# A fused recurrence, convolution and gated attention layer: other router matmuls, another GpSimd order, and a convolution shared by two engines

## What was changed

The logits become 16 fp16 products: weights are 32 router columns (16 high, 16 low parts, scaled), the moving side is 128 columns of h's high or low part, and the chunks go to four groups of 32 PSUM partitions. ScalarE copies that 128x128 result to SBUF, and one fp32 matmul with a folding vector adds it up to 128x16. The products stand behind q, the fold behind k. The sign sums move from before the first half of v to behind it, and VectorE makes the signs after q's rotation. GpSimd rotates k before it writes the route matrix. In the convolution ScalarE makes the current tap (8 activations), VectorE adds the past tap with 8 fused multiply-adds (before: four products and one sum on VectorE), and silu and the splitting of h go by halves.

```diff
...
@@ -397,8 +402,6 @@
             def step(i, slot, main, nxt, nxt2, prev, prev2):
                 n, p = i + 1, i - 1
                 if main:
-                    if not opening(i):
-                        route_logits(i)
                     unit_ready(i, UQ)
                     bank_free(i, 0, prev2)
                     after(pe, s_hlo, 2 * i + 1)
@@ -408,18 +411,21 @@
                 if prev:
                     gate_max_turn(p)
                 if main:
+                    if not opening(i):
+                        route_products(i)
                     unit_ready(i, UK)
                     bank_free(i, 1, prev2)
                     project(ps_g[1], h_hi, h_lo, UK, s_kp)
                     if opening(i):
                         for r in range(5, 9):
                             bound_row(r)
-                        pe.wait_ge(s_wroute, 8)
-                        route_logits(i)
-                    sign_sums(i)
+                        pe.wait_ge(s_rw, 8)
+                        route_products(i)
+                    route_logits(i)
                     unit_ready(i, UV)
                     after(pe, s_q, i + 1)
                     project(ps_g[0], h_hi, h_lo, UV, s_vp)
+                    sign_sums(i)
                     after(pe, s_rq, i + 1)
                     transposes(ps_t[0], rot_q, s_qtp, as_is)
                     unit_ready(i, UV + 1)
@@ -471,13 +477,21 @@
                 else:
                     after(pe, s_sg, 2 * (i - 1) + g + 1)
 
+            def route_products(i):
+
+                after(pe, s_hlo, 2 * (i + 1))
+                for a in (h_hi, h_lo):
+                    for kc in range(KC):
+                        rows = slice(kc % 4 * 2 * H, (kc % 4 + 1) * 2 * H)
+                        last = nc.tensor.matmul(ps_t[1][rows, 0:P], w_route_hl[:, kc * 2 * H:(kc + 1) * 2 * H],
+                                                a[:, kc * P:(kc + 1) * P], start=(a is h_hi and kc < 4),
+                                                stop=(a is h_lo and kc >= 4))
+                last.then_inc(s_dlp, 1)
+
             def route_logits(i):
 
-                after(pe, s_h, i + 1)
-                for kc in range(KC):
-                    last = nc.tensor.matmul(ps_t[1][:, 0:H], fa[:, kc * P:(kc + 1) * P], w_route[:, kc * H:(kc + 1) * H],
-                                            start=(kc == 0), stop=(kc == KC - 1))
-                last.then_inc(s_dl, 1)
+                after(pe, s_dlc, i + 1)
+                nc.tensor.matmul(ps_t[1][:, P:P + H], logits_t, r_sum, start=True, stop=True).then_inc(s_dl, 1)
 
             def gate_max_turn(p):
                 after(pe, s_gm2, p + 1)
@@ -633,11 +647,12 @@
                     after(act, s_sp, i)
                     A(q_sb, ps_g[0][:, :], ACT.Silu, scale=inv[:, UQ:UQ + 1]).then_inc(s_q, 1)
                     if not opening(i):
-                        route_prob(i)
+                        copy_logits(i)
                     act.wait_ge(s_kp, i + 1)
                     A(k_sb, ps_g[1][:, :], ACT.Copy, scale=inv[:, UK:UK + 1]).then_inc(s_k, 1)
                     if opening(i):
-                        route_prob(i)
+                        copy_logits(i)
+                    route_prob(i)
                 if nxt:
                     seed(n)
                 if main:
@@ -669,16 +684,22 @@
                     silu_gate(i, 1)
                 if nxt:
                     normed_x(n, (slot + 1) % 4)
-                    silu_h(n)
-                    split_h(n, 0)
-                    split_h(n, 1)
+                    conv_now(n)
+                    for g in range(2):
+                        silu_h(n, g)
+                        split_h(n, g)
                 if nxt2:
                     exp_k(i + 2, (slot + 2) % 4)
+
+            def copy_logits(i):
+                act.wait_ge(s_dlp, i + 1)
+                after(act, s_dl, i)
+                A(logits_t, ps_t[1][:, 0:P], ACT.Copy).then_inc(s_dlc, 1)
 
             def route_prob(i):
                 act.wait_ge(s_sgp, i + 1)
                 after(act, s_cf, i)
-                A(pr, ps_t[1][:, 0:H], ACT.Abs).then_inc(s_th, 1)
+                A(pr, ps_t[1][:, P:P + H], ACT.Abs).then_inc(s_th, 1)
                 act.wait_ge(s_th, 2 * i + 1)
                 A(pr, pr, ACT.Tanh, scale=0.5).then_inc(s_th, 1)
 
@@ -689,13 +710,23 @@
                     part = slice(g * HALF, (g + 1) * HALF)
                     A(vx[:, part], x_ring[:, slot, part], ACT.Identity, scale=rs2, bias=nb2).then_inc(s_xn, 1)
 
-            def silu_h(n):
-                act.wait_ge(s_pre, n + 1)
-                A(fa[:, :], fa[:, :], ACT.Silu).then_inc(s_h, 1)
+            def conv_now(n):
+                act.wait_ge(s_x2, n + 1)
+                for g in range(2):
+                    act.wait_ge(s_xnp, 2 * n + g + 1)
+                    for c in range(4):
+                        k = 4 * g + c
+                        last = A(fa[:, k * P:(k + 1) * P], ps_t[g][:, c * P:(c + 1) * P], ACT.Copy, scale=cw1[:, k:k + 1])
+                    last.then_inc(s_z, 1)
+
+            def silu_h(n, g):
+                part = slice(g * HALF, (g + 1) * HALF)
+                act.wait_ge(s_pre, 2 * n + g + 1)
+                A(fa[:, part], fa[:, part], ACT.Silu).then_inc(s_h, 1)
 
             def split_h(n, g):
 
-                act.wait_ge(s_h, n + 1)
+                act.wait_ge(s_h, 2 * n + g + 1)
                 after(act, s_gp, 2 * n)
                 A(h_hi[:, g * HALF:(g + 1) * HALF], fa[:, g * HALF:(g + 1) * HALF], ACT.Copy,
                   scale=sw[:, len(UNITS):len(UNITS) + 1]).then_inc(s_hhi, 1)
...
@@ -782,6 +814,30 @@
                 V.tensor_reduce(w_route.rearrange("p (k h) -> p k h", h=H)[:, 2 * c:2 * c + 2, 8 * u:8 * u + 8],
                                 routed[m % 2].rearrange("p (k h d) -> p k h d", k=2, d=DV), AX_X, ALU.add)\
                  .then_inc(s_wroute, 1)
+
+            def split_route_weights():
+
+                V.tensor_reduce(r_sum, ident[:, :].rearrange("p (j h) -> p h j", h=H), AX_X, ALU.add).then_inc(s_rw, 1)
+                dve.wait_ge(s_rw, 2)
+                dve.wait_ge(s_wsc, UV + 2)
+                V.tensor_scalar(r_bound, r_max, mx[:, UV:UV + 1], mx[:, UV + 1:UV + 2], ALU.mult, ALU.max).then_inc(s_rw, 1)
+                dve.wait_ge(s_rw, 3)
+                V.tensor_scalar(r_bound, r_bound, TINY, None, ALU.max).then_inc(s_rw, 1)
+                dve.wait_ge(s_rw, 4)
+                V.reciprocal(r_scale, r_bound).then_inc(s_rw, 1)
+                dve.wait_ge(s_rw, 5)
+                V.tensor_scalar(r_scale, r_scale, W_TOP, None, ALU.mult).then_inc(s_rw, 1)
+                V.tensor_scalar(r_inv, r_bound, mx[:, U:U + 1], LN_BOUND / (W_TOP * H_TOP), ALU.mult, ALU.mult)\
+                 .then_inc(s_rw, 1)
+                dve.wait_ge(s_rw, 7)
+                dve.wait_ge(s_wroute, 8)
+                hl = w_route_hl.rearrange("p (k s h) -> p k s h", s=2, h=H)
+                rows = w_route.rearrange("p (k h) -> p k h", h=H)
+                V.tensor_scalar(r_sum, r_sum, r_inv, None, ALU.mult).then_inc(s_rws, 1)
+                V.tensor_scalar(hl[:, :, 0, :], rows, r_scale, None, ALU.mult).then_inc(s_rws, 1)
+                dve.wait_ge(s_rws, 2)
+                V.scalar_tensor_tensor(hl[:, :, 1, :], rows, r_scale, hl[:, :, 0, :], ALU.mult, ALU.subtract)\
+                 .then_inc(s_rw, 1)
 
             def centre(u):
 
@@ -841,9 +897,6 @@
                     V.tensor_reduce(ossq, by_head(squares, DV), AX_X, ALU.add).then_inc(s_ss, 1)
                 if nxt:
                     denominator_terms(n)
-                if main:
-                    signs(i)
-                if nxt:
                     denominator_scan(n)
                 if prev:
                     out_scale(p)
@@ -851,6 +904,7 @@
                     dve.wait_ge(s_q, i + 1)
                     after(dve, s_op, 2 * i)
                     rotate(dve, V, i, 0, q_sb, rot_q, s_r1q, s_rq)
+                    signs(i)
                     if opening(i):
                         lo_unit(4)
                 if nxt:
@@ -891,9 +945,7 @@
                 if main:
                     gate_scale(i)
                 if nxt:
-                    conv_products(n, 0)
-                    conv_products(n, 1)
-                    conv_sum(n)
+                    conv_past(n)
                 if prev:
                     final(p, 0, (slot + 3) % 4)
                 if nxt:
...
@@ -981,13 +1032,16 @@
                 dve.wait_ge(s_x2, n + 1)
                 norm_stats(n, xs, st2, mv2, s_bn2, s_ag2)
 
-            def conv_sum(n):
-
-                dve.wait_ge(s_z, 2 * (n + 1))
-                dve.wait_ge(s_z2, 2 * (n + 1))
-                now = fa[:, :].rearrange("p (r b) -> p r b", b=NB)[:, :, 1:NB]
-                past = seg[:, 0:C].rearrange("p (r b) -> p r b", b=NB)[:, :, 0:NB - 1]
-                V.tensor_tensor(now, now, past, ALU.add).then_inc(s_pre, 1)
```

(48 more changed lines are left out.)

## The program it belongs to

```python
def reference(x, ctx, g_xattn, g_ffn, ...):
    # 1: a decayed running average (WKV) along the 512 steps
    x = x + tanh(g_xattn) * wkv(decay, first, k=layernorm(x), v=ctx)
    # 2: routed linear attention over the first axis (length 8)
    z = layernorm(x)
    h = silu(shift_by_one(z) * conv_w[:, 0] + z * conv_w[:, 1])
    q, k, v, g = silu(h @ Wq), h @ Wk, h @ Wv, h @ Wg      # 512, 512, 1024, 1024 wide
    q, k = rotary(q), rotary(k)                            # 16 heads of 32
    logits = einsum('bhld,hdr->bhlr', v, router_w)         # 2 routes for each head
    scores = softmax(logits); onehot = one_hot(argmax(scores))
    q_exp = q * (scores * onehot) / cumsum(onehot);  k_exp = k * onehot
    o = (tril(q_exp @ k_exp.T) * 32 ** -0.5) @ v
    o = normalise each head of o
    return x + tanh(g_ffn) * ((silu(g) * o) @ Wout)
```

## The kernel as it stood

| what | before |
| --- | --- |
| time, median of 3 (lowest to highest) | 1753.68 us (1753.19 to 1754.88) |
| profiled execution, its own time | 1754.45 us |
| its span | 1752.7 us |
| PE busy | 1624.3 us, 93% |
| DVE busy | 1465.3 us, 84% |
| ACT busy | 741.6 us, 42% |
| POOL busy | 612.2 us, 35% |
| PE's share of the chain that ended last | 88% |
| DVE's share of that chain | 8% |

### Its profile

The page is one execution under the profiler, slowest core; times in us unless marked ns, Lnnn a source line. Parts: engine busy times, 40 slices in busy tenths (PEclk is TensorE's granted clock), DMA queues, the critical chain, the costliest instruction groups (busy, mean ns, idle before and its releaser), DMA issues.

```text
span 1752.7 us, 37624 instructions
## 1 busy us (share of the span) xinstructions
PE 1624.3 (93%) x15799; PEld 866.7 (49%) x15799; DVE 1465.3 (84%) x2004; ACT 741.6 (42%) x933; POOL 612.2 (35%) x716
## 2 busy tenths in 40 slices
PE   0445999999999999999999999999999999999996
PEld 0123555555555555555555555555555555555552
DVE  7898988888889888888898888888888888889832
ACT  4835344344443443444434434444344444443420
POOL 1421433443223434432234344322343444223321
PEclk9867999999999999999999999999999999999998
DMA  9500011111100111111111111110001111100000
GB/s 269 191 13 25 5 33 37 37 38 38 28 25 30 29 37 37 37 38 29 27 30 28 37 37 38 37 35 24 30 25 37 38 37 38 37 25 26 14 13 25
DMA packets 23416, 70.77 MB, mean 40 GB/s; under 512 B 2256, under 2 KB 2512, under 8 KB 23248
## 3 DMA queue, kind: packets, MB, share of 16 engines
q1 hardware_dynamic: 23248, 68.37, 13.6%
HBM read 51.59 MB, written 16.78 MB: 39 GB/s over the span
## 4 chain that ended last, share of the span: by engine, by line
PE 88%; DVE 8%; issue 2%; ACT 1%; POOL 1%; DMA 0%; SPq 0%; POOLq 0%; DVEq 0%; ACTq 0%
PE ps_g L383 25%; PE ps_g L384 24%; PE ps_g L387 24%; PE ps_o L535 4%; PE ps_t L478 3%; PE ps_t L375 3%; PE ps_o L375 2%; DVE big L775 2%; PE ps_t L520 1%; PE ps_s L520 1%; DVE seg L823 1%; DVE big L792 0%; PE ps_s L497 0%; DVE seg L814 0%; DMA small<-in_g_ffn 0%
## 5 line engine op out<-in xcount | busy, mean ns | idle before, releaser
L383 PE MATMUL ps_g<-big,h_hi 128*128 128x512 f16 x1536 | 585.5, 381 | 3.2 <-DVE h_lo L996 3.2
L384 PE MATMUL ps_g<-big,h_hi 128*128 128x512 f16 x1536 | 585.4, 381 | 0.0
L387 PE MATMUL ps_g<-big,h_lo 128*128 128x512 f16 x1536 | 584.9, 381 | 0.0
L387 PEld LDWEIGHTS ps_g<-big,h_lo 128*128 128x128 f16 x1536 | 150.7, 98 | 183.8 <-issue 4.2
L1149 POOL TENSOR_TENSOR small<-small 128x1 f32<-128x1 f32 x64 | 14.2, 221 | 648.8 <-DVE small L808 648.6
L383 PEld LDWEIGHTS ps_g<-big,h_hi 128*128 128x128 f16 x1536 | 158.7, 103 | 165.0 <-issue 7.3
L384 PEld LDWEIGHTS ps_g<-big,h_hi 128*128 128x128 f16 x1536 | 150.7, 98 | 165.3 <-issue 3.4
L383 PE MATMUL ps_g<-big 128*128 128x512 f16 x512 | 195.3, 382 | 0.7 <-DVE big L884 0.7
L384 PE MATMUL ps_g<-big 128*128 128x512 f16 x512 | 194.8, 380 | 0.0
L387 PE MATMUL ps_g<-big 128*128 128x512 f16 x512 | 194.7, 380 | 0.0
L1168 POOL TENSOR_TENSOR vx<-vx,ek 128x1024 f32<-128x1024 f32 x32 | 75.3, 2353 | 337.0 <-ACT ek L607 326.1
(11 more groups left out here) (158 smaller groups left out, 2902.5 us busy)
## 6 DMA issues: line engine op xcount, KB each, us to landing
x_ring<-in_x SPq DMA_DIRECT2D x32, 512.0 KB
vx<-in_ctx SPq DMA_DIRECT2D x32, 512.0 KB
out<-x_ring SPq DMA_DIRECT2D x32, 512.0 KB
big<-in_wv SPq DMA_DIRECT2D x2, 2048.0 KB, 21.1
big<-in_wg SPq DMA_DIRECT2D x2, 2048.0 KB, 20.7
big<-in_wout SPq DMA_DIRECT2D x2, 2048.0 KB, 20.1
big<-in_wq SPq DMA_DIRECT2D x1, 2048.0 KB, 14.5
big<-in_wk SPq DMA_DIRECT2D x1, 2048.0 KB, 20.1
```

The costliest lines, as they stand in the source:

```text
L383: nc.tensor.matmul(dst[:, :], hi, hi_of(u)[:, kc * HALF:(kc + 1) * HALF], start=(kc == 0), stop=False)
L384: nc.tensor.matmul(dst[:, :], hi, lo_of(u)[:, kc * HALF:(kc + 1) * HALF], start=False, stop=False)
L387: last = nc.tensor.matmul(dst[:, :], lo, hi_of(u)[:, kc * HALF:(kc + 1) * HALF], start=False, stop=(kc == KC - 1))
```

## Expected

TensorE, never idle in the steps, was taken to bound the kernel: 1.34 us less a step saves 41 us in 31 steps, waits add 3 and the opening 1, so 1753.7 - 41 + 4 = 1717 us, range 1703 to 1737.

## Timing with the edit

The edit saved 1.6% of the run time.

The kernel takes 1726.8 us after the change (median of 4, 1724.74 to 1729.82), against 1753.97 us before (median of 4): a ratio of 0.9844 with a 95% interval of 0.9831 to 0.9856, so 27 us less.

The account below looks back on a forecast made before the run.

Parts of the forecast that it names:

- TensorE sets the steps: Steps between opening and end: TensorE never idles in a 50 us step, so only less TensorE work there saves time.
- 1.34 us less a step: TensorE's chain: old logits of 1.89 us replaced by products of 0.4 and fold of 0.15, saving 41 us in 31 steps.
- The products overlap: The 16 router products on TensorE: on separate 32-wide tiles they overlap, taking 0.4 us instead of 0.88 in a row.
- The other engines keep up, with waits of 0.1 us a step: VectorE and ScalarE in each step: ScalarE reached about 1 us sooner, only small new waits, 3 us in all.
- The slack is at the route match: VectorE's sums end at 846.4, TensorE comes at 846.9: 0.5 us of slack that a shorter TensorE step would use up.
- way to a slower kernel: Convolution activations delay ScalarE, signs behind q's rotation come late, TensorE waits 2 us a step: 1774 us; slower: chance 0.06.
- 1 us for the opening: Opening: VectorE takes 1 us more there for the split router weights.

## Review

### Why the prediction was right, and where it was wrong

The forecast was 1717 us, range 1703 to 1737; the kernel takes 1726.8 us, against 1753.97 before. The main cause of the outcome: the new router products take 1.20 us off TensorE in each of the steps (49.93 to 48.73 us), and the new convolution gets the other engines out of the way in time, so that the 1.20 us count. The opening and the end give 7.4 of 37.2 us back.

- **TensorE sets the steps.** Right. Before and after, the usual step between opening and end has no wait of TensorE in it, and those steps give all of the gain: 34.9 us in 29 of them, against 29.8 us between the spans.
- **1.34 us less a step.** The mechanism was right, the size 0.14 us too large. The products took 0.34 us (forecast 0.4) and the fold 0.13 (0.15). Left out was what such small matmuls do to the next one: the projection behind the products takes 0.32 us instead of 0.22, q's first one, now straight behind the values, 0.32 instead of 0.23, and the transposes behind the sign sums 0.49 instead of 0.44. 1.34 + 0.08 for the two overestimates - 0.10 - 0.09 - 0.05 = 1.18, against 1.20 us measured. The trace before has such a price too: 0.32 us for the projection behind the 64 small matmuls of the values.
- **The products overlap.** Right, and tested: with all 16 in one group of 32 partitions, and into one result, they took 1.00 us instead of 0.34, the step rose by 0.66 us and the kernel took 1745.2 us. The Trainium skill, in "TensorE: Matmul & The Clock Gate", section "Why this matters for your kernels", advises such column groups and gives a gain of 2.38 times for three of them at 512 columns. This case agrees in kind: four groups at 128 columns gained 1.00 / 0.34 = 2.9 times.
- **The other engines keep up, with waits of 0.1 us a step.** There are no such waits in the middle of the run. The net gain that the forecast counted, 1.34 - 0.1 = 1.24 us a step, lies so near the measured 1.20 partly by luck: a gain 0.14 us too large and waits that did not come cancel. VectorE did start its stretch about 1 us sooner, after 1.25 us of waiting instead of 2.33. But the forecast treated this as a small help, and it is half of the matter. With the old convolution and everything else new, the step was 49.92 us and the kernel took 1758.8 us. With the old logits and everything else new, it was 49.97 us and 1758.5 us. Neither part gains anything without the other. With both taps of the convolution left on VectorE and only the work by halves kept, the step was 48.97 us and the kernel took 1731.0 us, so most of the convolution's share comes from the halves.
- **The slack is at the route match.** The forecast read 0.5 us there. It is there, but the first place to give was another. With the old convolution TensorE waited 0.69 us at the sign sums: ScalarE's lateness moved VectorE by 1.25 us, and q's rotation and the signs, now beside GpSimd's rotation of k, took another 1.46 us. The forecast's way to a slower kernel, late signs behind q's rotation, was thus real in kind. With the whole change the signs have 2.1 us to spare in the usual step, but in the first step behind the opening TensorE did wait 2.47 us for them, once instead of in each step. GpSimd's new order is a small part of this: with k's rotation put back behind the route matrix, the step was 48.95 us and the kernel took 1733.0 us.
- **1 us for the opening.** This is the step that failed. With the gain of 1.20 us counted in 31 steps, as the forecast did, the opening and the end together cost 7.4 us. The forecast counted only what VectorE has to do more of, the split router weights, at 1 us; they took 2.13 us in the trace, and a maximum of the router's weights another 1.20 us. It didn't follow ScalarE's order. In the opening ScalarE makes the high fp16 half of each weight unit (512 columns of weights) and VectorE the low half from it. ScalarE's routing probabilities stand ahead of the high half of the fifth unit, and they wait for signs that now come behind q's rotation. ScalarE stood 10.78 us and VectorE behind it 4.64 us. With that high half made ahead of the probabilities and nothing else changed, the kernel took 1721.2 us, 5.6 us less by the medians. Between the two traces it is 5.0 us less, and 0.9 of these lie ahead of the edit's place, so the edit is worth 4.1. VectorE also waits 5.05 us for the current tap, because ScalarE's activations stand behind its half of the second unit. The traces tell these delays apart at the low half of the third weight unit, measured from VectorE's copy of the identity matrix ahead of its first split: it starts after 54.6 us before the change and after 60.9 us with it, but after 57.7 us both with the old convolution put back and with the old logits put back. Each of the two parts costs 3.3 us up to there. How much of that reaches the end wasn't tried.

In the sum, the forecast took 36.7 us off the time, and the spans of the two profiled executions differ by 29.8. Of the 6.9 us between them, about 6 come from the opening and the end (7.4 us instead of 1) and about 1 from the steps (37.2 us instead of 38). The medians differ by only 27 us: the profiled execution before lies 0.5 us above its median, the one after 2.1 us below its own. The times of the new kernel spread over 5 us, those of the old one over 2 us. The two longer executions of the new kernel show a mean granted clock of 0.975, the two shorter ones 0.976 and 0.977; what sets it isn't shown. Which of the changed orders, apart from GpSimd's, is needed wasn't tried either. So the need for the new convolution is shown only with the signs behind q's rotation.

### What to carry to other kernels

When an engine that never waits is made faster, find the longest loop through the others and see what shortens it by as much: here 1.2 us off TensorE was worth nothing until the convolution and ScalarE's silu came by halves, and the two changes looked useless one at a time. When an instruction on an in-order engine is made to wait for a later event, look at everything that stands behind it, in the opening as well as in the steady steps. A loop of steps multiplies a gain, but costs that came once, 7.4 us in all, still took a fifth of it.

### What the runs showed of the hardware

- Small matmuls with 32 output columns and 128 moving columns cost 0.021 us each in four column groups and 0.063 us each in one (0.34 and 1.00 us for 16). The full-size matmul behind either takes 0.32 us instead of 0.22.
- Where VectorE and GpSimd both read SBUF, an instruction's time changed with a microsecond or two of phase: two sine products of VectorE took 0.75 us just ahead of GpSimd's rotation and 2.35 us beside it, and those of GpSimd 1.89 us or 4.52 us. The Trainium skill, in "SBUF — State Buffer", section "SBUF: two separate sides", calls the port pair that the two share an exclusive lock, taken by a VectorE operation with two SBUF inputs or by a GpSimd one for a whole instruction. By that rule these instructions wait for each other. The traces agree in kind, with 1.6 and 2.6 us more for a pair of instructions; no run here tells a lock from shared bandwidth.
- Eight activations of 128 columns out of PSUM took 2.18 us on ScalarE, and eight fused multiply-adds on VectorE, overlapping with them, 2.10 us.
